# A two-layer graph network on one core: running sums of layer 1 in PSUM, single-word loads by GpSimd, x loads ahead of the weights, zero fill in runs of 8.7 KB

**Profile.** One profiled execution on the slowest core, in us unless ns is written; L12 is line 12 of the kernel. 1 busy time (PEld: TensorE's weight loads), 2 busy tenths in 40 slices (PEclk: granted clock), 3 DMA queues, 4 the chain that ended last, 5 costly groups with the idle time before them and its releaser, 6 DMA issues. The chain is left out here.

```text
span 4667.1 us, 26336 instructions
## 1 busy us (share of the span) xinstructions
PE 922.2 (20%) x3111; PEld 611.6 (13%) x3111; DVE 2264.2 (49%) x9482; ACT 397.2 (9%) x994; POOL 3394.4 (73%) x3539
## 2 busy tenths in 40 slices
PE   6301101111120000000292222112222222101036
PEld 6301001011010000000141111001111111100025
DVE  2107665665566656655563434434334334334347
ACT  2001001001010000000051000000000000000015
POOL 6677777777777777777556777777777777777764
PEclk6556555555555555555595555555555555555569
DMA  9813333333333222222285666665666666666669
GB/s 339 307 38 117 119 92 94 119 103 102 100 103 111 77 78 88 87 77 78 89 280 179 209 233 219 210 230 205 215 226 221 218 221 226 218 215 214 208 213 320
DMA packets 347657, 793.59 MB, mean 170 GB/s; under 512 B 78438, under 2 KB 217035, under 8 KB 323972
## 3 DMA queue, kind: packets, MB, share of 16 engines
q1 hardware_dynamic: 150162, 378.14, 23.0%
q0 software_dynamic: 139424, 279.69, 19.8%
q10 hardware_dynamic: 57938, 134.62, 7.6%
HBM read 420.40 MB, written 371.83 MB: 170 GB/s over the span
## 5 line engine op out<-in xcount | busy, mean ns | idle before, releaser
L460 POOL DMA_INDIRECT sb_big<-x,sb_idx x1564 | 1524.3, 975 | 513.1 <-issue 476.5
L460 POOL DMA_INDIRECT sb_big<-zu_rows,sb_idx x1564 | 1479.6, 946 | 490.9 <-issue 476.6
L1264 DVE SCALAR_TENSOR_TENSOR sb_big<-sb_big,sb_keepc 128x256 f32<-128x256 f32 x1518 | 741.8, 489 | 534.6 <-DMA sb_big<-x,sb_idx 481.9
L642 PE MATMUL ps_T<-sb_ident,sb_xg 128*128 128x128 f32 x308 | 87.3, 380 | 2513.7 <-DMA sb_xg<-x 1407.7
L1034 DVE TENSOR_TENSOR sb_big<-ps_V,sb_big 128x2176 f32<-128x2176 f32 x46 | 111.5, 2425 | 596.7 <-DMA sb_big<-zu_rows,sb_idx 596.7
L642 PEld LDWEIGHTS ps_T<-sb_ident,sb_xg 128*128 128x128 f32 x308 | 55.0, 195 | 2558.2 <-issue 1932.0
L1028 DVE TENSOR_TENSOR_SCAN ps_V<-ps_V,sb_big 128x34 f32<-128x34 f32 x2944 | 357.1, 211 | 14.8 <-issue 14.8
L1264 DVE SCALAR_TENSOR_TENSOR sb_big<-sb_scratch,sb_keepc,sb_big 128x256 f32<-128x256 f32 x46 | 22.3, 485 | 697.9 <-DMA sb_big<-x,sb_idx 660.9
L1077 DVE TENSOR_TENSOR_SCAN sb_big<-ps_E,sb_big 128x34 f32<-128x34 f32 x2944 | 355.4, 205 | 1.6
L460 POOL DMA_INDIRECT sb_hn<-rows,sb_nidx x196 | 190.4, 971 | 89.2 <-issue 56.7
L776 ACT COPY sb_tileT<-ps_T 128x256 f32<-128x256 f32 x154 | 56.9, 369 | 1419.1 <-PE ps_T L642 1416.8
(11 more groups left out here) (233 smaller groups left out, 1946.4 us busy)
## 6 DMA issues: line engine op xcount, KB each, us to landing
rows<-sb_big SPq DMA_DIRECT2D x46, 2816.0 KB, 10.1
rows<-sb_big SPq DMA_DIRECT2D x46, 1536.0 KB, 6.0
rows<-sb_big ACTq DMA_DIRECT2D x46, 1224.0 KB, 4.6
z_at_start<-sb_zero ACTq DMA_DIRECT2D x46, 1088.0 KB, 9.5
sb_big<-z_at_start SPq DMA_DIRECT2D x46, 1088.0 KB, 5.0
sb_xg<-in_x_dram SPq DMA_DIRECT2D x42, 768.0 KB, 6.0
own<-sb_hn SPq DMA_DIRECT2D x28, 896.0 KB, 8.9
sb_big<-own SPq DMA_DIRECT2D x28, 896.0 KB, 5.2
```

The source lines that it names most:

```text
L460: pool.indirect_dma_start(to, None, table, bass.IndirectOffsetOnAxis(ap=index.bitcast(U32), axis=0), **more).then_inc(done, 16)
L642: mm = pe.transpose(T[b % depth][:, k * P:(k + 1) * P], xg[0][:, b, k * P:(k + 1) * P], ident[:, :])
L1264: dve.scalar_tensor_tensor(out=slot1[s][:, j, :], in0=before, scalar=keepc[:, j:j + 1], in1=slot1[s][:, j, :], op0=ALU.mult, op1=ALU.add). ...
```

**Starting point.**

| what | us |
|---|---|
| median of 3 runs | 4668.51 |
| lowest and highest run | 4653.02, 4676.73 |
| profiled execution: its own time | 4669.47 |
| profiled execution: span, first to last instruction | 4667.1 |

**Task.**

```python
def layer0(Z):                                   # Z = x
    ZU = einsum('nd,kdr->knr', Z, U)
    logits = (ZU[:, src] * ZU[:, dst]).sum(-1) / 4
    alpha = softmax of logits over the edges of one dst
    agg = segment_sum(alpha * ZU[:, src], dst)
    Z_half = 0.5 * Z + 0.5 * einsum('k,knr,kdr->nd', softmax(head_w), agg, U)
    residual = Z_half - (Z_half @ Dmat.T) @ Dmat
    return relu(Z_half + 0.5 * (residual @ Dmat) - 0.05)

def layer1(x):
    mean = segment_sum(x[src], dst) / max(count(dst), 1)
    return relu(mean @ W_l.T + b_l + x @ W_r.T) + x

x = layernorm(x + layer0(x))
x = layernorm(x + layer1(x))
```

**Patch.**

- Running sums of layer 1: a column's sum is written to PSUM (`sums_at`: a ring of two groups of four columns in `V0`, two banks each, and a fifth bank for the chunk's last two columns), and the sum of the column before is read from there; `car` lies in PSUM too (`E0`). ACT copies each group back into the slot (`keep_sums`: eight copies of 1024 words and one of 512 to a chunk), when the sum that follows the group is done. DVE waits, at the first column of a group, for the copy of the group that held the place. SP's stores wait for ACT's copies (`col_copied`). `CA` goes from 22 to 24.
- Layer 1's background work goes in steps between those copies (in the first chunk of a round), with one buffer each (`depth` 1).
- The two single-word loads go from SP to POOL, behind POOL's constants and ahead of its first gather.
- `load_weights` goes from ahead of SP's x loop to behind the last `zu` store.
- The zero tile is 2176 words of `zs[1]`'s place, and a fill writes one run of 8704 bytes per partition.
- One more DVE copy in the mend brings `car` from PSUM to `scratch`.

```diff
-    CA = 22
+    CA = 24
+    GC = 4
+    NGC = -(-C // GC)
-        zero = sb("zero", [P, C * F // 4])
+        zero = regA[:, C * F:2 * C * F]
+        def sums_at(j):
+            at = (j // GC) % 2 * GC * D + j % GC * D if j < (NGC - 1) * GC else 2 * GC * D + j % GC * D
+            return V0[:, at:at + D]
+        car = E0[:, 0:D]
...
# SP
-                with nc.allow_non_contiguous_dma(reason="a word of each partition"):
-                    sp.dma_start(dst_i[1:P, 0:1], whole_d[:, COLS - 1:COLS]).then_inc(edges_loaded, 16)
-                    sp.dma_start(dst_i[0:P - 1, COLS + 1:COLS + 2],
-                                 dst[COLS:COLS * (P - 1) + 1:COLS].rearrange("(p c) -> p c", c=1)
-                                 ).then_inc(edges_loaded, 16)
             load_edges()
-            load_weights()
...
                     store_zu(i, s)
+            load_weights()
...
-                sp.wait_ge(col_summed, c * C + CA)
+                sp.wait_ge(col_copied, c * NGC + CA // GC)
                 sp.dma_start(edge_cols(rows1, c)[:, 0:CA, :], slot1[s][:, 0:CA, :]).then_inc(r_stored[s], 16)
-                sp.wait_ge(car1_saved, c + 2)
+                sp.wait_ge(col_copied, (c + 1) * NGC)
# POOL
+            pool.wait_ge(pads_set, 3)
+                pool.dma_start(dst_i[1:P, 0:1], whole_d[:, COLS - 1:COLS]).then_inc(edge_ends, 16)
+                pool.dma_start(dst_i[0:P - 1, COLS + 1:COLS + 2],
+                               dst[COLS:COLS * (P - 1) + 1:COLS].rearrange("(p c) -> p c", c=1)
+                               ).then_inc(edge_ends, 16)
# ACT
-              act.dma_start(z_flat[...].rearrange("p (a c) -> p a c", a=4),
-                            zero[:, :].unsqueeze(1).broadcast_to([P, 4, C * F // 4])).then_inc(zero_filled[q], 16)
+              act.dma_start(z_flat[...], zero).then_inc(zero_filled[q], 16)
...
+            def keep_sums(i, s, with_background):
+                c = S1 * i + s
+                for g in range(NGC):
+                    cols = slice(GC * g, min(GC * (g + 1), C))
+                    if g < NGC - 1:
+                        act.wait_ge(col_summed, c * C + GC * (g + 1) + 1)
+                    else:
+                        act.wait_ge(car1_saved, c + 2)
+                    act.copy(slot1[s][:, cols, :], V0[...]).then_inc(col_copied, 1)
+                    if with_background and g <= GB:
+                        background_step(1, i, g)
-            rounds(act, NG, lambda g: background(1, g))
+            rounds(act, NG, lambda i: [keep_sums(i, s, s == 0) for s in range(S1)])
# DVE
-            dve.wait_ge(edges_loaded, 16 * 8)
+            dve.wait_ge(edges_loaded, 16 * 6)
+            dve.wait_ge(edge_ends, 32)
...
+                    if j % GC == 0:
+                        g = j // GC
+                        held = (c - 1) * NGC + NGC - 2 + g if g < 2 else c * NGC + g - 1 if g < NGC - 1 else c * NGC
+                        wait(dve, col_copied, held)
-                    before = car if j == 0 else slot1[s][:, j - 1, :]
-                    dve.scalar_tensor_tensor(out=slot1[s][:, j, :], in0=before, scalar=keepc[:, j:j + 1],
+                    before = car if j == 0 else sums_at(j - 1)
+                    dve.scalar_tensor_tensor(out=sums_at(j), in0=before, scalar=keepc[:, j:j + 1],
                                              in1=slot1[s][:, j, :], op0=ALU.mult, op1=ALU.add
-                dve.tensor_copy(car, slot1[s][:, C - 1, :]).then_inc(car1_saved, 1)
+                dve.tensor_copy(car, sums_at(C - 1)).then_inc(car1_saved, 1)
+            mend(dve.tensor_copy(scratch[:, 512:512 + D], car), read_next=False)
```

More of the change, by code:

```diff
@@ L456, in _ @@
                                pattern=[[-1, P]], channel_multiplier=P).then_inc(consts_done, 1)
+            whole_d = dst[0:COLS * (P - 1)].rearrange("(p c) -> p c", c=COLS)
+            pool.wait_ge(pads_set, 3)
+            with nc.allow_non_contiguous_dma(reason="a word of each partition"):
+                pool.dma_start(dst_i[1:P, 0:1], whole_d[:, COLS - 1:COLS]).then_inc(edge_ends, 16)
+                pool.dma_start(dst_i[0:P - 1, COLS + 1:COLS + 2],
+                               dst[COLS:COLS * (P - 1) + 1:COLS].rearrange("(p c) -> p c", c=1)
+                               ).then_inc(edge_ends, 16)
             def gather(to, table, index, done, limit=None):
@@ L633, in background @@
                 right_of = M if layer == 0 else WT[:, 1]
-                depth = 1 if layer == 0 else 2
                 def body(g):
@@ L639, in body @@
                         if b < GB:
-                            wait(pe, bg_copied[layer], GB * g + max(b + 1 - depth, 0))
+                            wait(pe, bg_copied[layer], GB * g + b)
                             for k in range(KD):
-                                mm = pe.transpose(T[b % depth][:, k * P:(k + 1) * P], xg[0][:, b, k * P:(k + 1) * P],
+                                mm = pe.transpose(T[0][:, k * P:(k + 1) * P], xg[0][:, b, k * P:(k + 1) * P],
                                                   ident[:, :])
@@ L646, in body @@
                             m = b - 1
-                            o = O[m % depth][:, 0:D]
-                            wait(pe, bg_out[layer], GB * g + max(m + 1 - depth, 0))
+                            o = O[0][:, 0:D]
+                            wait(pe, bg_out[layer], GB * g + m)
                             if layer == 1:
@@ L710, in _ @@
             background(1)
-            pe.wait_ge(mend_dve, DA + 3)
+            pe.wait_ge(mend_dve, DA + 4)
             for k in range(KD):
@@ L739, in fill @@
                 wait(act, zero_filled[q], 16 * k)
-                act.dma_start(z_flat[:, bass.ds((NZ * k + q) * C * F, C * F)].rearrange("p (a c) -> p a c", a=4),
-                              zero[:, :].unsqueeze(1).broadcast_to([P, 4, C * F // 4])).then_inc(zero_filled[q], 16)
+                act.dma_start(z_flat[:, bass.ds((NZ * k + q) * C * F, C * F)], zero).then_inc(zero_filled[q], 16)
             act.wait_ge(zero_set, 1)
@@ L768, in _, with background_step @@
             act.activation(hw[:, 1, :], hw[:, 0, :], ACT.Exp, bias=hws[:, 0:1]).then_inc(w_exp, 1)
+            def background_step(layer, g, b):
+                if b < GB:
+                    act.wait_ge(bg_turned[layer], GB * g + b + 1)
+                    act.copy(tileT[b % 2][:, 0:KD * P], T[0][:, 0:KD * P]).then_inc(bg_copied[layer], 1)
+                if b == 0:
+                    wait(act, bg_stored[layer], 16 * g)
+                else:
+                    act.wait_ge(bg_made[layer], GB * g + b)
+                    to, o = hg[0][:, b - 1, :], O[0][:, 0:D]
+                    ins = act.activation(to, o, ACT.Identity, bias=neg_step[:, 0:1]) if layer == 0 else act.copy(to, o)
+                    ins.then_inc(bg_out[layer], 1)
+                if b == GB:
+                    act.wait_ge(bg_out[layer], GB * (g + 1))
+                    act.sem_inc(bg_done[layer], 1)
             def background(layer, g):
-                depth = 1 if layer == 0 else 2
                 for b in range(GB + 1):
-                    if b < GB:
-                        act.wait_ge(bg_turned[layer], GB * g + b + 1)
-                        act.copy(tileT[b % 2][:, 0:KD * P], T[b % depth][:, 0:KD * P]).then_inc(bg_copied[layer], 1)
-                    if b == 0:
-                        wait(act, bg_stored[layer], 16 * g)
-                    else:
-                        act.wait_ge(bg_made[layer], GB * g + b)
-                        to, o = hg[0][:, b - 1, :], O[(b - 1) % depth][:, 0:D]
-                        ins = act.activation(to, o, ACT.Identity, bias=neg_step[:, 0:1]) if layer == 0 else act.copy(to, o)
-                        ins.then_inc(bg_out[layer], 1)
-                act.wait_ge(bg_out[layer], GB * (g + 1))
-                act.sem_inc(bg_done[layer], 1)
+                    background_step(layer, g, b)
             def weights_of_edges(i, with_background):
@@ L876, in _ @@
             node_groups(0)
-            rounds(act, NG, lambda g: background(1, g))
+            def keep_sums(i, s, with_background):
[4 more added lines that the diff above has]
+                        act.wait_ge(col_summed, c * C + GC * (g + 1) + 1)
+                    else:
+                        act.wait_ge(car1_saved, c + 2)
+                    width = (cols.stop - cols.start) * D
+                    first_word = (g % 2) * GC * D if g < NGC - 1 else 2 * GC * D
+                    act.copy(slot1[s][:, cols, :],
+                             V0[:, first_word:first_word + width].rearrange("p (c f) -> p c f", f=D)
+                             ).then_inc(col_copied, 1)
+                    if with_background and g <= GB:
+                        background_step(1, i, g)
+            rounds(act, NG, lambda i: [keep_sums(i, s, s == 0) for s in range(S1)])
+            for c in range(S1 * NG, NCH):
+                keep_sums(c // S1, c % S1, False)
             node_groups(1)
```

(3 more changed lines are left out.)

14 lines of the change are left out of this document (7 added, 7 removed).

**After the run.** Run time went down by 0.95%.

| | before | after |
|---|---|---|
| median, lowest and highest of 17 runs each, us | 4656.19 (4650.28 to 4709.73) | 4618.69 (4598.43 to 4653.36) |
| ratio of the medians, 95% interval | | 0.9905 [0.9878, 0.9932] |
| profiled execution, span, us | 4667.1 | 4616.9 |

The changed kernel is faster by 0.95%, 37.5 us between the medians and 50.2 us between the two profiled executions. The forecast was 4620.5 us. The interval of the ratio covers 32 to 57 us, so the 50 us of the profiled pair lie inside it.

What follows compares the result with a forecast made beforehand. POOL was taken as the bound, issuing gathers back to back, 1.251 us each in layer 0 and 1.280 in layer 1. 4669.5 - 43 - 1 - 4 = 4621.5 us profiled, so 4620.5 us median; range 4602 to 4642.

Steps and rivals of the forecast that it cites:

- What holds up a gather: Layer 1's sums: two SBUF operands lengthen gathers; one moved to PSUM brings 975 ns to 946, 43 us less.
- One operand in SBUF doesn't hold up a gather: Layer 1's sums: with only the gathered column in SBUF, a gather should take layer 0's 946 ns.
- Rival A: Layer 1: the remaining SBUF operand, pointer scalar or DVE run length holds up gathers, sums in PSUM give nothing; 4664 us, 6%.
- The way back: ACT's copies from PSUM into layer 1's slot: 1.02 us each, background step 4 us, 45 us of cover, no cost.
- no stall: Layer 1's sums: ACT's copy of a group ends ahead of the 2.1 us at which DVE wants the place.
- rival C: First chunk of a round in layer 1: slow background steps make POOL wait for slots; 4733 us at 12 us a step, 3%.
- The end of layer 1: POOL's 19.60 us wait between layer 1's last gather and the mend changes by -1 us, from -4 to +3.
- The opening: Up to the first scatter: 4 us gained, from -9 to +5, with projection ending at 145 us and a 23 us store.
- 5% at the most: Fills in the opening: gain of longer runs in an engine's rate, 23.8 to 25.1 GB/s, left in the range.
- The skill's rule on turns: Last `zu` store beside fills: a store's 57 descriptors need about five turns, opening ends at 206 us, total 5 us lower.
- Single words and weights: Opening: word loads in POOL's idle 21.2 us cost 0; without words and weights ahead, SP's next x load goes 11 us earlier.
- The sum: Whole kernel: 4669.5 - 43 - 1 - 4 = 4621.5 us for the profiled execution, 4620.5 us for the median.

Runs made afterwards that it cites:

- psum_in_sbuf_out: Kernel before, layer 1's sum reading a constant in PSUM instead of the sum before, output in SBUF, running left out; layer 1 gathers 945 ns.
- sbuf_in_psum_out: Changed kernel, layer 1's sum reading a constant in SBUF instead of the sum before, output in PSUM, running left out; layer 1 gathers 971 ns.
- one_in_psum_out: Changed kernel, layer 1's sum replaced by a product of the gathered column and its keep word, written to PSUM; gathers 945 ns.
- one_in_sbuf_out: Kernel before, layer 1's sum replaced by a product of the gathered column and its keep word, SBUF to SBUF; gathers 970 ns.
- opening_only: Kernel before with only the change's edits of the opening, layer 1 as it was; 4658.76 us, ratio 0.9989.
- weights_first: Changed kernel with the weight loads ahead of the x loop again; third x load at 19.86 us, first scatter at 211.97 us.

**Why the prediction was right, step by step.**

- **What holds up a gather.** Right for the change, for a reason that was stated too broadly. The operand moved to PSUM is what counts (`psum_in_sbuf_out`, `sbuf_in_psum_out`), and 43.0 us against the 43 forecast is what it gave. "One operand in SBUF doesn't hold up a gather" is true of the sum with one operand in PSUM, L1209's form, but not of a step from SBUF to SBUF. Rival A fell here, but the ground given against it was too wide: a lone SBUF operand is harmless with the other operand in PSUM (945 ns, `psum_in_sbuf_out`) or with the output there (945, `one_in_psum_out`), not by itself (970, `one_in_sbuf_out`). An output in PSUM doesn't help a step with two SBUF operands (971, `sbuf_in_psum_out`).
- **The way back.** A copy of 1024 columns takes 1.01 us (1.02 forecast), a background step with one buffer 3.68 us (4, in 3.58 to 5.0). The forecast's "no stall" held for DVE only in chunks without background work: in the others the ring's places come back every 3.68 us where DVE wants one every 2.1, and DVE waits 79.3 us for ACT in the whole stage. It is hidden, and POOL's idle time in front of the layer's gathers stays "issue" but for the wait at its start, so rival C is absent.
- **The end of layer 1.** The wait ahead of the mend fell by 2.15 us, and it is as short in the other profiles with this layer 1 (17.4 to 17.6 us, against 19.5 to 19.6 with the old one). -1 was forecast, in -4 to +3. The 1.5 us more that went behind it are within what that stretch varies by.
- **The opening.** 3.2 us at the first scatter in this pair, -4 forecast, and 4.5 us on average at the opening's end, over the profiles of either opening. But two of its terms were missed and cancelled, which is luck. The projection ended at 149.3 us instead of the 145 forecast (147.4 to 153.1 in the four profiles). The third x load came 10 us earlier, but the one behind it only 2.7 (29.61 instead of 32.28 us), and 7 us arrived; what holds the later loads is open. And the `zu` store took 18.5 us instead of 23, or 13.8 to 14.5 in the three other profiles. That queues take turns packet by packet was right; the size of a turn was 0.33 us and not 0.41, and not every row stood behind a fill packet: in `opening_only` 421 packets of q10 passed beside 709 of q1 from 157 to 166 us. Longer runs gave more than "5% at the most": 13.88 MB in 90.5% of 16 engines' 37 us, from 163 to 200 us in the changed kernel, is 25.9 GB/s of an engine against 23.8, or 9%.
- **The skill's rule on turns.** The other count, five turns for a store's descriptors by the packets that the Trainium skill ("DMA: Bandwidth & Descriptors", section "Queues, rings and completion order") describes, would be some 1.7 us of long fills, an estimate with one fill packet of 347 ns to a turn. The store took 10.8 to 15.5 us longer than without fills, and packets passed one for one, so that count doesn't hold for these stores.
- **Single words and weights.** The words cost POOL 0.74 and 0.59 us of its idle stretch, inside the bounds. That moving the weights helps was assumed with the words in one term; with the words gone, `weights_first` shows nothing for it.
- **The sum.** -48 was forecast for the profiled execution, -50.2 came. The medians differ by 37.5 only, since before's profiled execution lies 13 us above its median of 17 runs: the forecast took it for a typical one by three runs. So the median's nearness to the forecast, 2 us, is in part luck: from the median of 17 runs the same -48 would have given 4608, still inside the range. The node stage of layer 0 was the unseen spread; it happened to last as long in both profiled executions (178.2 and 178.9 us), and with that stage still, runs of one kernel lie within 6 us.

**What to carry to other kernels.**

A GpSimd engine that issues gathers back to back pays for VectorE's steps beside it: for a step with two tensor operands put one of them in PSUM, for one with a single operand its output, and look at the gather's mean beside and without them in the trace to see if it is worth it. Before believing a difference of 1%, look for a stage whose length varies between executions of one kernel, and see its granted clock. Long DMA runs moved 9% more per second of an engine's time here but make a short store of small rows wait longer behind them on the same engines.

**What the runs showed of the hardware that was not expected.**

- TensorE, busy for 20 of 20 us at a granted clock of 0.50, stayed there for a time that differs between executions: in `opening_only` the window 2300 to 2320 us shows 0.94 already, in `psum_in_sbuf_out` 2400 to 2420 still 0.50, with 41 matmuls a window against 73 later. With twenty matmuls of 128 x 512 in the idle stretch ahead it was at 1.00 within 2 us of the stage's first own step in both kernels that had them, and the spread of runs went from 44 and 48 us to 6. Why the stage's own matmuls don't do so at once is not settled.
- A step of VectorE with a single operand, from SBUF to SBUF, lengthens gathers beside it to 1.02 us; the same step into PSUM doesn't (945 ns on average).
- The two loads of 127 single words took 0.25 and 12.48 us on SP's queue (the second in the earlier trace rows), and 0.74 and 0.59 us when GpSimd issued them.
- Short rows of one queue, most of them of 256 bytes, and fill packets of 8704 bytes of another passed one for one (242 and 242 in 5 us), so a short store beside such packets waits by their length.
